# Attention over eight images on one core: the last head accumulated in two banks of its own, q and k of a head ending two tiles later, and the row maxima set within the products of v

## What was changed

- The last head (7) no longer uses the sums of GpSimd and the two-part accumulation. Its tiles 0 to 3 fill bank a and tiles 4 to 7 bank b, one bank for each half of the queries, with numerator and denominator together. For every tile it has four matmuls with the high exponentials instead of two, and none with ones. The copies to SBUF, the added parts and the sums of that head are gone; VectorE inverts and scales straight from PSUM, the first half in four pieces of 128 columns during tiles 4 to 7, the second in two pieces after the last tile.
- q and k of head h+2 end with tile 6 of head h instead of tile 4. The first unit of the next head's q and k stays at tile 7, so two fewer units stand ahead of head 0, and the projection's units begin two tiles later.
- The DMA queue's order follows. Head h-2 is placed before the inverses of head h-1 are stored; a head's split is made in tile 6 of the next head, where it was in tile 1 of the one after. The first load of layer 1's v weights comes after the placing of head 6.
- In the two lists ahead of head 0 and of layer 1, maxima stand between halves of v's (or of q and k's) products.

```diff
-    ("v", 0), ("v", 1), ("qk", 0, 0), ("qk", 0, 1), ("v", 2), ("qk", 1, 0), ("v", 3), ("max", 0, 0), ("qk", 1, 1), ("max", 0, 1),
-    ("v", 4), ("max", 0, 2), ("va", 5), ("max", 0, 3), ("vb", 5), ("max", 0, 4), ("va", 6), ("max", 0, 5), ("vb", 6),
-    ("max", 0, 6), ("v", 7),
+    ("v", 0), ("v", 1), ("qk", 0, 0), ("qk", 0, 1), ("v", 2), ("qk", 1, 0), ("v", 3), ("max", 0, 0),
+    ("qka", 1, 1), ("max", 0, 1), ("qkb", 1, 1), ("va", 4), ("max", 0, 2), ("vb", 4), ("va", 5), ("max", 0, 3), ("vb", 5),
+    ("va", 6), ("max", 0, 4), ("vb", 6), ("max", 0, 5), ("va", 7), ("max", 0, 6), ("vb", 7),
...
-    ("max", HEADS, 3), ("v1a", 4), ("max", HEADS, 4), ("v1b", 4), ("max", HEADS, 5), ("max", HEADS, 6), ("v1a", 5),
-    ("max", HEADS, 7), ("v1b", 5), ("v1a", 6), ("v1b", 6), ("v1a", 7), ("s1",), ("v1b", 7),
+    ("max", HEADS, 3), ("v1a", 4), ("max", HEADS, 4), ("v1b", 4), ("v1a", 5), ("max", HEADS, 5), ("v1b", 5), ("max", HEADS, 6),
+    ("v1a", 6), ("max", HEADS, 7), ("v1b", 6), ("v1a", 7), ("s1",), ("v1b", 7),
...
+FIRST_PIECES = 4
+PIECES = tuple(
+    (n, slice(i * HALF // pieces, (i + 1) * HALF // pieces)) for n, pieces in enumerate((FIRST_PIECES, 2)) for i in range(pieces)
+)
+
+
+
+PROJECT_FROM = 5 * ST + 7
...
-    if h + 2 < HEADS and j < 5:
-        return ("qk", h + 2, 0, KT - 1) if j == 0 else ("qk", h + 2, 1, j - 1)
+    if h + 2 < HEADS and j < 7:
+        return ("qk", h + 2, 0, j + 1) if j < KT - 1 else ("qk", h + 2, 1, j - KT + 1)
     if h + 3 < HEADS:
-        return ("qk", h + 3, 0, j - 5)
+        return ("qk", h + 3, 0, 0)
...
+    return QT - 1 if h < LAST else 0
...
+        def last_v_low(j):
+
+            return v_all[:, v_start(j, LAST) : v_start(j, LAST) + D]
...
+                    if h:
+                        spread_denominators(b, h - 1, 1)
+                    if h > 1:
+                        place_head(b, h - 2)
+                    if h == LAST:
+                        wait_filled(b, ("s", LAST - 1, ST - 1))
+                        load_wp(3)
+                    if h:
+                        store_inverses(b, h - 1)
                     if h + 2 < HEADS:
                         move_high(b, h + 2, 0)
                     if h:
-                        spread_denominators(b, h - 1, 1)
+                        return_inverses(b, h - 1)
...
+                        moves(b, h + 2, 1)
...
+                        load_wv1(0)
                         sp.wait_ge(wp1_read, b + 1)
                         load_wv1(1)
...
-                for h in range(HEADS):
+                for h in range(LAST):
                     add_tile(h, 0)
                     if h:
                         low_sum(h - 1, 1)
                     add_tile(h, 1)
-                    if h == LAST:
-                        low_head(h - 2)
                     add_tile(h, 2)
-                    if 1 < h < LAST:
-                        low_head(h - 2)
                     if h:
                         merge_head(h - 1)
-                    if h == LAST:
-                        low_sum(h, 0)
                     add_tile(h, QT)
-                    if h < LAST:
-                        low_sum(h, 0)
-                    else:
+                    low_sum(h, 0)
+                    add_tile(h, QT + 1)
+                    if h:
                         scale_head(h - 1)
-                    add_tile(h, QT + 1)
-                    if 0 < h < LAST:
-                        scale_head(h - 1)
-                    if h < LAST:
-                        add_tile(h, QT + 2)
-                add_rest()
-                low_sum(LAST, 1)
+                    add_tile(h, QT + 2)
+                    if h:
+                        low_head(h - 1)
+                assert steps[0] == ADD_STEPS, steps
+                low_sum(LAST - 1, 1)
+                merge_head(LAST - 1)
+                scale_head(LAST - 1)
                 low_head(LAST - 1)
-                assert steps[0] == ADD_STEPS, steps
                 r = rows_of(LAST)
-
-                def scale_piece(i):
-                    c = tail_columns(i)
-                    pool.wait_ge(tail_inverse, b * 2 + i + 1)
-                    nc.gpsimd.tensor_tensor(hf[r, c], hf[r, c], ha[r, PIECES[i][1]], ALU.mult).then_inc(tail_scaled[0], 1)
-                    pool.wait_ge(tail_scaled[0], b * 2 + i + 1)
-
-                def low_piece(i):
+                for i in range(len(PIECES) - 1):
                     pool.wait_ge(tail_hi, b * len(PIECES) + i + 1)
                     c, q = tail_columns(i), tail_queries(i)
                     nc.gpsimd.tensor_tensor(hl[3][r, q], hf[r, c], hh[3][r, q].bitcast(F32), ALU.subtract).then_inc(tail_lo, 1)
                     pool.wait_ge(tail_lo, b * (len(PIECES) - 1) + i + 1)
...
-                        split = {0: (h + 2, 0), 4: (h + 2, 1)}.get(j) if h + 2 < HEADS else None
+                        split = {2: (h + 2, 0), 6: (h + 2, 1)}.get(j) if h + 2 < HEADS else None
                         if i + 1 < HEADS * ST:
                             head_exp_high(b, i + 1)
                             head_exp_full(i + 1)
-                        if j == QT - 1 or (j == ST - 1 and h < LAST):
+                        if h < LAST and j % QT == QT - 1:
                             copy_a(h, j // QT)
-                        if j == QT - 1:
-                            high_sum(h, 0)
-                        if j == (ST - 2 if h == LAST else ST - 1):
-                            high_sum(h, 1)
+                            high_sum(h, j // QT)
                         if split:
                             split_qk(b, *split)
                         if h and j == 0:
                             copy_b(h - 1, 1)
-                        if j == QT:
+                        if h < LAST and j == QT:
                             copy_b(h, 0)
-                        if h > 1 and j == 1:
-                            head_hi(h - 2)
+                        if h == LAST and j > QT:
+                            tail_hi_piece(j - QT - 1)
+                        if h and j == ST - 2:
+                            head_hi(h - 1)
...
-                    c = tail_columns(i)
-                    ps = bank["acc"][:, half(1)]
-                    nc.vector.reciprocal(inverse[D:P, piece], ps[D:P, piece])
-                    summed = nc.vector.tensor_tensor(hf[D:P, c], ps[0:D, piece], hf[D:P, c], ALU.add)
-                    if i == len(PIECES) - 1:
-                        summed.then_inc(drained["acc"], 1)
-                        dve.wait_ge(drained["acc"], use(b, ("pv",), done=1))
-                    else:
-                        piece_link(summed)
-                    nc.vector.tensor_tensor(hf[D:P, c], hf[D:P, c], inverse[D:P, piece], ALU.mult).then_inc(tail_scaled[n], 1)
+                    r, c = rows_of(LAST), tail_columns(i)
+                    ps = bank["acc"][:, half(n)]
+                    if i == 0:
+
+                        dve.wait_ge(add_lo, (b + 1) * UNITS)
+                    if i == FIRST_PIECES:
+
+                        dve.wait_ge(h_lo, (b + 1) * LAST)
+                    link(nc.vector.reciprocal(hf[r, c], ps[D:P, piece]))
+                    nc.vector.tensor_tensor(hf[r, c], ps[0:D, piece], hf[r, c], ALU.mult).then_inc(
+                        drained["acc"] if i == len(PIECES) - 1 else tail_scaled, 1
+                    )
 
                 for h in range(HEADS):
                     for j in range(ST):
                         maximum = max_of(h, j)
-                        if h == LAST and j == QT + 1:
-                            add_b()
                         if maximum:
                             row_max(b, *maximum, only=0)
                         if j == 1:
                         head_exp_lo(h, j, 1)
                         if h and j == 2:
                             invert_denominators(h - 1)
-                        if h == LAST and j >= QT + 2:
-                            invert_piece(j - QT - 2)
+                        if h == LAST and j >= QT:
+                            if j == QT:
+                                dve.wait_ge(pv_done, 1 + b * TILES + LAST * ST + QT)
+                            normalise_piece(j - QT)
...
+                def last_pv_hi(j, a):
+
+                    i = LAST * ST + j
+                    if (j, a) == (0, 0):
+                        pe.wait_ge(a_taken, (b + 1) * UNITS)
+                    if (j, a) == (QT, 0):
+                        pe.wait_ge(b_taken, (b + 1) * UNITS)
+                    if a == 0:
+                        pe.wait_ge(e_hi, b * TILES + i + 1)
+                    key, n = key_tiles(j)[a]
+                    ps, moving = bank["acc"][:, half(n)], eh[i % 2][:, half(a)]
+                    nc.tensor.matmul(ps, head_low_v(LAST, key), moving, start=key == 0, stop=False)
+                    last = nc.tensor.matmul(ps[0:D, :], last_v_low(key), moving, start=False, stop=False)
+                    if a:
```

(130 more changed lines are left out.)

39 lines of the change are left out of this document (1 added, 38 removed).

## What the kernel has to compute

```python
# layer 0, x: (8, 512, 1024), 8 heads of 64 channels
xn = group_norm(x)                                   # 32 groups
q, k, v = split(einsum('bcn,oc->bon', xn, qkv_w).reshape(8 * 8, 192, 1024), 3)
attn = softmax(einsum('bct,bcs->bts', q, k) / 8)
h = einsum('bts,bcs->bct', attn, v).reshape(8, 512, 1024)
x = einsum('bcn,oc->bon', h, proj_w) + proj_b + x
# layer 1: one head, q and k are the same 64 channels, v has 512
q = k = einsum('dc,bcn->bdn', Wq, x) + bq
attention = softmax(einsum('bdn,bdm->bnm', q, k))
out = gamma * einsum('bcj,bij->bci', einsum('ec,bcn->ben', Wv, x) + bv, attention) + x
```

## Where the time went without the edit

| | |
|---|---|
| measured, median of 3 runs | 2936.21 us (2935.88 to 2936.36) |
| the profiled execution's own time | 2934.3 us |
| its span | 2932.5 us |
| TensorE busy, matmuls | 2808.5 us (96%), 11664 matmuls |
| VectorE busy | 2173.7 us (74%) |
| ScalarE busy | 1717.7 us (59%) |
| GpSimd busy | 1424.9 us (49%) |
| mean busy share of the DMA queue | 34.4% of 16 engines |

### Profiler output for the unedited kernel

How to read it: one execution, slowest core, us unless ns; L and a number is a source line. 1 busy time by engine, 2 the same in 40 slices (tenths; PEclk the granted TensorE clock), 3 DMA queues, 4 the chain that set the end, 5 groups by cost and what they waited for, 6 DMA issues and landing times.

```text
span 2932.5 us, 36045 instructions
## 1 busy us (share of the span) xinstructions
PE 2808.5 (96%) x11664; PEld 2174.4 (74%) x11664; DVE 2173.7 (74%) x3438; ACT 1717.7 (59%) x2275; POOL 1424.9 (49%) x1119
## 2 busy tenths in 40 slices
PE   5999999999999999998999989999999998999987
PEld 4777787767877677776777768777687776777766
DVE  5787767877688776887768877688776887768875
ACT  3677437764377643776437764377544775457743
POOL 2577116770267702776037750377513774137731
PEclk9999999999999999999999999999999999999999
DMA  8343223432244322443124431344313543135320
GB/s 307 104 118 102 80 72 104 110 96 80 72 118 105 93 72 78 126 105 87 65 79 130 116 91 45 96 126 104 106 44 85 139 100 94 44 90 137 89 58 29
DMA packets 170970, 285.54 MB, mean 97 GB/s; under 512 B 71200, under 2 KB 71328, under 8 KB 167328
## 3 DMA queue, kind: packets, MB, share of 16 engines
q1 hardware_dynamic: 170784, 283.25, 34.4%
HBM read 135.08 MB, written 28.02 MB: 56 GB/s over the span
## 4 chain that ended last, share of the span: by engine, by line
PE 87%; DMA 3%; POOL 3%; DVE 2%; issue 2%; SPq 2%; ACT 2%; POOLq 0%; ACTq 0%; DVEq 0%
PE ps_s L1478 10%; PE ps_s L1479 8%; PE ps_misc L1472 8%; PE ps_acc L1540 7%; PE ps_acc L1556 7%; PE ps_misc L1420 7%; PE ps_misc L1422 6%; PE ps_misc L1421 6%; PE ps_s L1420 4%; PE ps_s L1421 4%; PE ps_s L1422 4%; PE ps_acc L1709 2%; PE ps_misc L1709 2%; PE ps_acc L1700 2%; PE ps_acc L1699 2%; PE ps_misc L1699 2%
## 5 line engine op out<-in xcount | busy, mean ns | idle before, releaser
L853 ACT ACTIVATE eh<-ps_s 128x1024 fp32r<-128x1024 f32 (+1 forms) x640 | 602.2, 941 | 587.3 <-PE ps_s L1479 543.7
L1120 DVE TENSOR_REDUCE mx_half<-ps_misc 128x1 f32<-128x512 f32 x992 | 681.1, 690 | 298.6 <-PE ps_misc L1472 274.2
L1175 DVE TENSOR_TENSOR el<-ps_s,eh 128x512 fp32r<-128x512 f32 x1024 | 693.8, 681 | 56.9 <-ACT ps_s L856 55.4
L856 ACT ACTIVATE ps_s<-ps_s 128x1024 f32<-128x1024 f32 (+1 forms) x640 | 598.7, 936 | 0.0
L1540 PE MATMUL ps_acc<-eh,v_all 128*128 128x512 f32 x1024 | 399.0, 399 | 18.8 <-ACT ha L902 18.8
L712 POOL TENSOR_TENSOR e_add<-e_add,eh 128x512 f32<-128x512 f32 x272 | 350.9, 1290 | 97.5 <-ACT eh L853 85.6
L1478 PE MATMUL ps_s<-q_hh,k_hl 128*128 128x512 f32 x896 | 374.4, 418 | 13.2 <-DVE el L1175 5.6
L1479 PE MATMUL ps_s<-q_lm,k_h 65*128 65x512 f32 x896 | 358.1, 400 | 0.0
L1556 PE MATMUL ps_acc<-el,v_all 128*66 128x512 f32 (+1 forms) x1024 | 323.7, 397 | 7.5 <-DVE el L1175 7.5
L712 POOL TENSOR_TENSOR hf<-hf,eh 128x512 f32<-128x512 f32 x224 | 289.1, 1291 | 35.3 <-ACT eh L853 22.7
L709 POOL TENSOR_TENSOR e_add<-eh 128x512 f32<-128x512 f32 x72 | 93.1, 1293 | 430.7 <-ACT eh L853 430.1
(11 more groups left out here) (177 smaller groups left out, 5724.9 us busy)
## 6 DMA issues: line engine op xcount, KB each, us to landing
w_qk<-qk_hl SPq DMA_DIRECT2D x70, 512.0 KB, 4.3
w_v<-v_hl SPq DMA_DIRECT2D x22, 1024.0 KB, 5.4
x_in<-in_x SPq DMA_DIRECT2D x8, 2048.0 KB, 8.3
x_mid<-in_x SPq DMA_DIRECT2D x8, 2048.0 KB, 11.4
out<-x_mid SPq DMA_DIRECT2D x16, 1024.0 KB, 4.5
ha_other<-ha SPq DMA_DIRECT2D x112, 128.0 KB, 2.6
ha<-rden_row SPq DMA_DIRECT2D x112, 128.0 KB, 3.0
k_hl<-q_hh SPq DMA_DIRECT2D x96, 128.0 KB, 2.3
```

What stands on the lines that cost most here:

```text
L853: nc.scalar.activation(eh[i % 2][:, 0:width], src, ACT.Exp, scale=scale).then_inc(e_hi, 1)
L856: nc.scalar.activation(src, src, ACT.Exp, scale=scale).then_inc(e_full, 1)
L1120: drain(nc.vector.reduce_max(mx_half[h % 2][:, t, n : n + 1], misc(pair), AX_X), what)
L1175: low = nc.vector.tensor_tensor(el[i % 2][:, c], bank[S[j % 2]][:, c], eh[i % 2][:, c].bitcast(F32), ALU.subtract)
```

## Timing with the edit

The edit saved 1.3% of the run time.

The changed kernel takes 2898.9 us (median of 4 runs, 2897.4 to 2899.5) against 2936.3 us (2935.9 to 2939.3) on the same chip: 37.4 us less, ratio 0.987 with a 95% interval of 0.9853 to 0.9887. The prediction was 2879 us with a range of 2855 to 2912 us.

A forecast was written before the change was run, and what follows sets the result against it. TensorE, busy 96% of the span, was taken to bound the kernel: matmuls plus gaps. From 2936 us, 57 us came off (49 for the last head's stretch, 8 for the maxima), giving 2879 us, range 2855 to 2912 us.

The forecast's parts named there:

- the middle heads, taken as unchanged: Middle heads, where gaps between TensorE's matmuls are small: no change in time was forecast.
- The last head, forecast at 49 us: Last head's tile 1 to layer 1: 11 us of gaps less 3.5 less 1.4, about 6 an image, 49 for eight.
- the 0.8 us ahead of layer 1: Just before layer 1: a 0.8 us gap counted within the 3 to 4 us an image expected to stay.
- A wait of 2 us for the placing of head 6 stays.: Last head's stretch: placing starts earlier, but its DMA chain keeps its length, leaving a wait of about 2 us.
- The maxima within v's products, forecast at 8 us: Maxima placed within v's products: return most of 7.3 us of waits and of what hides beside it, 8 us.
- The way to the other side: Later q and k delay next head's maxima: 1.5 us in 6 heads, 8 images, 72 us, about 2950; slower: chance 0.07.

## Afterwards

### Why the time fell within the range, and which steps of the prediction were wrong

The kernel got 37.4 us faster (2936.3 to 2898.9 us), where 57 us had been forecast. The main cause of the gain is the last head: the two banks of its own removed the copy, the matmuls with ones and their waits ahead of the projection. With that and the queue's order alone, q and k and the maxima as before, the kernel took 2884.1 us, 54 us under the 2938.1 us beside it. The main cause of what is missing is the 2 MB load of x, which with q and k ending later runs into a row of maxima: with the load cut into four parts the kernel took 2846.5 us, 52 us less.

That 2898.9 us lies within the range of 2855 to 2912 us is in part luck. Two steps missed, in opposite directions: the middle heads, taken as unchanged, gave some 26 us, and the late row, left out of the sum, cost some 52 us.

- **The last head, forecast at 49 us.** I counted 11 us of gaps an image between its tile 1 and layer 1, let 3.5 us stay and took off 1.4 us for six matmuls. The trace after, in image 6, has 34.7 us there for 39.7, and 3.7 us of gaps; with the last head and the queue's order alone the gain is 54 us. The step held. What the 3.7 us are made of was only half foreseen: the 2 us of waiting are there, the 0.8 us ahead of layer 1 are gone, and 1.5 us are matmuls at the lower clock behind the wait.
- **A wait of 2 us for the placing of head 6 stays.** It did: 16.7 us in eight images where it was 15.0. In four of the eight images seven or eight matmuls behind the wait also start 0.43 us apart, which I had not counted; in the kernel before it was three images.
- **The maxima within v's products, forecast at 8 us.** Putting both lists back cost 11.3 us, the size forecast and a little more.
- **"The middle heads I take as unchanged" failed.** Four tiles there fell from 13.55 to 13.1 us, since neither the second half of q and k nor the scores wait for VectorE as before. With q and k put back in their tiles they took 13.5 to 13.6 us again. The net worth of this is 26 us: 2872.8 us with q and k put back, 2846.5 us with them late and the load cut up. The waits stood in the trace of before on the side of TensorE's weight loads, 44.7 and 25.0 us, and I had not priced them.
- **The way to the other side came true in part.** I had named a row of maxima that comes too late behind a longer queue, 1.5 us in each of six heads, 72 us, and gave a slower kernel a chance of 0.07. It came in one head of each image, with 4.0 to 6.0 us of idle time (40.6 us in all) and half the clock behind it (18.5 us more). I had looked at the tiles in which q and k end and not at what else the queue issues after them. With q and k, their weights' load (512 KB), the copy of k (256 KB) and the 2 MB of x all went two tiles later, from 8.9 us to 3.4 us ahead of a 2 KB row that must be back in about 5 us.

My first account of that wait, that the late 2 MB alone do it, fell too. With that load late and all else as before the kernel took 2943.8 us, 6 us more and not 70, because the 768 KB ahead of it were done and it took 8.6 us instead of 13.4. Moving it behind the row in the changed kernel gave only 2890.7 us, because the spread of the denominators was then the transfer behind it and took 9.0 us. In all three kernels the small transfer landed when the large one did, and with the load in four parts it still does, but each part takes 6 to 9 us instead of 11 to 14.

The traces place the gains and losses. Lengths in us, eight images together; the first row runs from the scores of head 0's tile 1 to those of the last head's tile 1, the second from there to the first scores of layer 1:

| | before | last head and queue's order alone | and the maxima's places | the whole change | and the load in four |
|---|---|---|---|---|---|
| heads 0 to 6 | 1514.5 | 1517.5 | 1515.6 | 1540.9 | 1488.5 |
| the last head to layer 1's scores | 593.1 | 539.4 | 530.0 | 544.2 | 545.3 |
| the rest of the span | 824.9 | 825.7 | 822.9 | 810.5 | 813.0 |

The last head's gain is all in the second row, the load's harm all in the first. From the third kernel to the fourth the second row grows and the third falls, as two units of the projection an image come into the last head and two of q and k leave the time ahead of head 0.

What stays open: within the last head's own stretch, how much of the 54 us is the queue's new order, which was never run apart from the last head; and whether the load in four parts would also help with q and k in their old tiles, which was not run, so the 26 us hold for the two together.

### What to carry to other kernels

When work moves in a static schedule, list the transfers that the queue issues behind it, with their bytes, and ask which small transfer comes next and how soon it must be back; here a row of 2 KB behind 2.8 MB landed with the last of them. Cut a large load that is not urgent into pieces that fit the free times of the queue. Look at the many short waits on the weight loads' side of the trace too: here they were 0.4 us each, and the tiles in which they went were 0.8 us a head shorter.

### What the runs showed of the hardware

- A small transfer in the same queue lands with the large one ahead of it: 2 KB took 11.2 us behind a load that still had 10.0 us to go, 5.6 us behind one with 5.4 us to go, 9.0 us directly behind one of 9.4 us, and 1.9 us with none ahead. In the kernel before, the changed one and the two with the load moved, the row or the spread behind the 2 MB landed 0.2 to 1.5 us behind them in all eight images, and never ahead. The Trainium skill, page "DMA: Bandwidth & Descriptors", section "Queues, rings and completion order", says that each DMA engine takes the descriptors of a ring in order; the traces agree.
- The same 2 MB take 8.4 to 9.5 us with nothing over 128 KB issued in the 4 us ahead of them, and 10.7 to 13.9 us with 768 KB issued in the 1.2 us ahead.
- After 6.0 us without a matmul the next ones start 0.43 us apart for some 4.7 us, at a granted clock of 0.51, which is 1.2 GHz; then 0.23 us again. The Trainium skill, page "TensorE: Matmul & The Clock Gate", section "Wait — 56ns, not 53.3ns?", gives 426.7 ns from start to start for 512 columns at the lower clock; the trace agrees.
- The lower clock also followed shorter waits of 2.0 us ahead of the last projections, though not in every image: in image 6 of the changed kernel seven matmuls start 0.43 us apart behind a wait of 2.04 us, while in image 6 of the kernel before none do behind a wait of 1.85 us.
